# Order of ScalarE's and VectorE's work around N in a group-norm, attention and convolution kernel

### What does this kernel compute?

```python
def reference(x, W_qkv, b_qkv, W_proj, b_proj, codebook, conv_bias):   # x: 16 images, 256 channels, 32 x 32
    def attention(x):                      # q = k = v = p, 8 heads of 32 channels
        p = einsum('oc,bchw->bohw', W_qkv, x) + b_qkv
        att = softmax(einsum('bhdn,bhen->bhde', p, p) * 1024 ** -0.5)
        return einsum('oc,bchw->bohw', W_proj, einsum('bhde,bhen->bhdn', att, p)) + b_proj
    x = x + attention(_gn(x))              # _gn: group norm, 32 groups
    x = x + depthwise_conv7x7(_gn(x))      # taps gathered from a codebook by a hash, with signs
    return x
```

### Which lines change?

ScalarE copies BT as soon as it is there, ahead of the normalisation of image i+2, and makes the first high half after the second copy of the Gram matrix. VectorE no longer makes one low half in front of the Gram copy and the other after the bias of the next step; it makes both after it has evicted N. Both transposes of an image are issued together, and the load stands ahead of them in the queue. GpSimd's fold waits for the bias instead of the low half. In step 0 N comes ahead of the Gram matrix of image 1, with other numbers of warm-up matmuls; half of the statistics of image 1 stand ahead of the first low parts, the second half of the Gram copy of image 0 stands after the statistics, and the codebook's stores stand earlier in the DMA queue, its gathers one half transpose later.

```diff
--- before.py
+++ after.py
@@ -341,20 +341,20 @@
                                        xs[:, h, :, :, :].rearrange("p k t q -> p (k t q)")).then_inc(xT_loaded, 16)
 
             def step(i, turn):
-                turn_round(i + 1, 1)
-                if not only(i, 0, B - 3, B - 2):
+                if not only(i, 0, B - 3):
                     load_later(i + 3, (turn + 3) % XBUFS)
-                if not only(i, B - 2):
-                    turn_round(i + 2, 0)
+                turn_round(i + 2, 0)
+                turn_round(i + 2, 1)
 
             load(2, 2)
             load(3, 3)
             turn_round(1, 0)
-            step(0, 0)
+            turn_round(1, 1)
             sp.wait_ge(book_cut, 1)
             for q in range(PARTS):
                 sp.dma_start(book_wide[q, :].rearrange("(k p j) -> p k j", k=COPIES, p=P),
                              book_parts[:, q, :].unsqueeze(1).to_broadcast([P, COPIES, BOOK // P])).then_inc(book_stored, 16)
+            step(0, 0)
             step(1, 1)
             sp.wait_ge(book_stored, PARTS * 16)
             sp.wait_ge(taps_zeroed, 1)
@@ -365,7 +365,7 @@
                                   [[TAP_W, KS], [-TAP_H, KS], [1, C]])
                     sp.dma_start(taps[q * TAPS + r * KS:q * TAPS + (r + 1) * KS, r + 1:r + 1 + KS, :], src)\
                       .then_inc(taps_gathered, 16)
-            for i in range(2, B - 1):
+            for i in range(2, B - 2):
                 step(i, i % XBUFS)
 
 
@@ -481,11 +481,11 @@
             with pool.Fori(1, B // 2 - 1) as it:
                 for u in range(2):
                     i = it * 2 + u
-                    pool.wait_ge(lo_out, i * CH + CH)
+                    pool.wait_ge(bias_ready, i + 1)
                     fold(i - 2, u)
                     power(i + 2)
                     parts(i + 2, u)
-            pool.wait_ge(lo_out, (B - 1) * CH)
+            pool.wait_ge(bias_ready, B - 1)
             fold(B - 4, 0)
             fold(B - 3, 1)
             fold(B - 2, 0)
@@ -601,17 +601,18 @@
                                          accum_out=ssum[:, h:h + 1]).then_inc(exp_done, 1)
                 copy_out(2)
                 copy_out(3)
-                if more:
+                if more and not only(i, 0):
                     copy_z(i + 1, 0)
+                act.wait_ge(bt_done, i + 1)
+                nc.scalar.activation(bt_sb, GB[:, :].rearrange("p (h c) -> p h c", h=CH), ACT.Copy).then_inc(bt_out, 1)
+                if only(i, 0):
+                    copy_z(1, 0)
                 if further:
                     normalise(i + 2, far, 0)
-                act.wait_ge(bt_done, i + 1)
-                nc.scalar.activation(bt_sb, GB[:, :].rearrange("p (h c) -> p h c", h=CH), ACT.Copy).then_inc(bt_out, 1)
-                if further:
-                    split_hi(i + 2, far, 0)
                 if more:
                     copy_z(i + 1, 1)
                 if further:
+                    split_hi(i + 2, far, 0)
                     normalise(i + 2, far, 1)
                     split_hi(i + 2, far, 1)
                 keep_aw(i)
@@ -798,8 +799,6 @@
                     ins = V.scalar_tensor_tensor(bias[own, :, own], w_rows[own, turn % 2, :, :], N / 2.0,
                                                  wcol[own, :].unsqueeze(2).to_broadcast([HEAD, CH, HEAD]), ALU.mult, ALU.mult)
                 ins.then_inc(bias_ready, 1)
-                if more and not only(i, 0):
-                    split_lo(i + 1, nxt, 1)
                 if further and not only(i, 0):
                     dve.wait_ge(x_loaded[far], loads_until(cycle, turn, 2) * 16)
                     sums = image_sums(far, QUARTERS)
@@ -839,8 +838,6 @@
                 ins.then_inc(w_att_ready, 1)
                 dve.wait_ge(w_att_ready, i + 1)
                 V.tensor_reduce(aw, w_att, AX.X, ALU.add).then_inc(aw_ready, 1)
-                if further:
-                    split_lo(i + 2, far, 0)
                 if more:
                     half_gram(i + 1, 1)
                 if not only(i, 0, 1):
@@ -853,6 +850,9 @@
                     ins = V.scalar_tensor_tensor(nT[:, m, d:d + P], ident[:, :], sd[:, turn, m:m + 1],
                                                  SN[:, m * C + d:m * C + d + P], ALU.mult, ALU.add)
                 ins.then_inc(n_out, 1)
+                if further:
+                    split_lo(i + 2, far, 0)
+                    split_lo(i + 2, far, 1)
 
             dve.wait_ge(fixed_ready, 1)
             for h in range(CH):
@@ -862,13 +862,14 @@
             dve.wait_ge(consts_loaded, N_CONST * 16)
             image_norm(0, 0)
             weight_parts(V, Chain(dve, wq_link, 2 * (PARTS - 1)), wqT_parts, wqT_sb, wrest[0:2], wq_ready)
+            dve.wait_ge(x_loaded[1], 16)
+            image_sums(1, QUARTERS[:2])
             for n in range(4):
                 first_split_lo(n)
-            dve.wait_ge(x_loaded[1], 16)
-            sums = image_sums(1, QUARTERS)
-            for h in range(CH):
-                half_gram(0, h)
+            sums = image_sums(1, QUARTERS[2:])
+            half_gram(0, 0)
             group_stats(1, sums)
+            half_gram(0, 1)
             steps(dve, step)
 
 
@@ -1010,7 +1011,9 @@
                 for j in range(1, 4):
                     x1(j)
                 if only(i, 0):
-                    warm_up(WARM_UP[1])
+                    warm_up(WARM_UP[0])
+                    pe.wait_ge(exp_done, 1)
+                    warm_up(2)
                 if more and not only(i, 0):
                     gram_half(i + 1, 0)
 
@@ -1018,9 +1021,7 @@
                 for h in range(CH):
                     ins = T.matmul(GB[:, h * C:(h + 1) * C], att[:, h, :], wpT_sb[:, h, :], start=True, stop=True)
                 ins.then_inc(bt_done, 1)
-                if only(i, 0):
-                    gram_half(1, 0)
-                if more:
+                if more and not only(i, 0):
                     gram_half(i + 1, 1)
 
                 pe.wait_ge(bt_out, i + 1)
@@ -1029,6 +1030,10 @@
                         ins = T.matmul(SN[:, m * C:(m + 1) * C], wq_sb[:, k, m * P:(m + 1) * P], bt_sb[:, k, :],
                                        start=(k == 0), stop=(k == CH - 1))
                 ins.then_inc(n_done, 1)
+                if only(i, 0):
+                    warm_up(WARM_UP[2])
+                    gram_half(1, 0)
+                    gram_half(1, 1)
 
             pe.wait_ge(consts_loaded, N_CONST * 16)
             pe.wait_ge(fixed_ready, 1)
```

### What did one profiled run look like?

The page is one execution under the profiler, slowest core; times in us unless marked ns, Lnnn a source line. Parts: engine busy times, 40 slices in busy tenths (PEclk is TensorE's granted clock), DMA queues, the critical chain, the costliest instruction groups (busy, mean ns, idle before and its releaser), DMA issues.

```text
span 505.1 us, 10092 instructions
## 1 busy us (share of the span) xinstructions
PE 460.6 (91%) x3162; PEld 397.3 (79%) x3162; DVE 422.0 (84%) x1102; ACT 335.3 (66%) x824; POOL 171.7 (34%) x181
## 2 busy tenths in 40 slices
PE   2849989989889988989999999989999999999995
PEld 2637768767766766776687788989999999999994
DVE  4787888878877887887898656799999999999894
ACT  1345756775676567567766466778888888788850
POOL 4210143234314323431443336606153333426020
PEclk9978999999999999999999999999999999999998
DMA  7643574446545544654444000244436172543445
GB/s 225 196 85 57 142 169 84 126 125 134 117 125 127 96 117 122 136 113 125 126 84 80 5 17 23 56 114 117 124 104 179 59 217 79 151 112 116 115 133 138
DMA packets 115339, 57.74 MB, mean 114 GB/s; under 512 B 74546, under 2 KB 109054, under 8 KB 115294
## 3 DMA queue, kind: packets, MB, share of 16 engines
q1 hardware_dynamic: 115308, 57.37, 45.3%
HBM read 24.69 MB, written 17.05 MB: 83 GB/s over the span
## 4 chain that ended last, share of the span: by engine, by line
PE 40%; DVE 22%; issue 15%; POOL 10%; ACT 6%; DMA 3%; SPq 2%; DVEq 0%; POOLq 0%; ACTq 0%
PE bank L1073 11%; PE bank L1075 10%; PE bank L1074 10%; POOL band L453 5%; PE bank L979 3%; POOL columns_room L430 3%; DVE bn L690 3%; DVE band L734 3%; ACT band L534 3%; PE bank L924 2%; DVE bias L798 2%; DVE squares L718 1%; DVE nt_room L853 1%; DVE yT L897 1%; ACT band L552 1%
## 5 line engine op out<-in xcount | busy, mean ns | idle before, releaser
L552 ACT ACTIVATE band<-bank,edge 128x192 f32<-128x192 f32 x488 | 153.6, 530 | 31.8 <-PE bank L1075 26.4
L1073 PE MATMUL bank<-yT,band 128*128 (+1 forms) x512 | 104.2, 285 | 1.3 <-DVE nt_room L895 1.3
L504 POOL TENSOR_TENSOR yT<-yT,soft_room 128x2048 f32 (+3 forms) x20 | 67.6, 3391 | 104.4 <-DMA soft_room<-shift_rows 103.7
L453 POOL TENSOR_TENSOR band<-band 128x1024 f32<-128x1024 f32 (+2 forms) x45 | 61.7, 1372 | 111.0 <-DVE band L734 94.2
L1075 PE MATMUL bank<-yT,band 128*128 (+1 forms) x512 | 99.1, 275 | 0.0
L1074 PE MATMUL bank<-yT,band 128*128 (+1 forms) x512 | 95.7, 269 | 0.0
L979 PE MATMUL bank<-nt_room,yT 128*128 128x256 f32 x384 | 86.8, 380 | 0.0
L1073 PEld LDWEIGHTS bank<-yT,band 128*128 128x128 f32 x512 | 77.6, 192 | 3.2 <-issue 1.7
L979 PEld LDWEIGHTS bank<-nt_room,yT 128*128 128x128 f32 x384 | 72.2, 190 | 9.2
L1074 PEld LDWEIGHTS bank<-yT,band 128*128 128x128 f32 x512 | 77.8, 192 | 0.0
L1075 PEld LDWEIGHTS bank<-yT,band 128*128 128x128 f32 x512 | 77.8, 192 | 0.0
(11 more groups left out here) (113 smaller groups left out, 643.7 us busy)
## 6 DMA issues: line engine op xcount, KB each, us to landing
out<-yT SPq DMA_DIRECT2D x15, 1024.0 KB, 5.8
yT<-in_x SPq DMA_DIRECT2D x11, 1024.0 KB, 5.4
band<-in_x SPq DMA_DIRECT2D x4, 1024.0 KB, 5.4
weights<-table_rows SPq DMA_DIRECT2D x16, 256.0 KB, 3.3
soft_room<-shift_rows SPq DMA_DIRECT2D x16, 128.0 KB, 6.1
yT<-in_x SPq DMA_DIRECT2D x2, 512.0 KB, 4.2
out<-yT SPq DMA_DIRECT2D x2, 512.0 KB, 3.8
band<-band SPq DMA_TRANSPOSE x30, 4.3
```

The lines of the kernel that those rows point to most:

```text
L453: ins = pool.tensor_tensor(sq[u][:, :, 0:half_rows], sq[u][:, :, 0:half_rows], sq[u][:, :, half_rows:2 * half_rows], ALU.add)
L504: return pool.tensor_tensor(own, own, shifts[:, u, chans, images].rearrange("p c b -> p b c").unsqueeze(3) .to_broadcast([P, images.stop - ...
L552: ins = nc.scalar.activation(dst, src, ACT.Copy, scale=keep)
L1073: T.matmul(dst[:, c, :, :], band[:, par, CB + ch, :], src, start=True, stop=False)
```

### How fast was the old version?

| | |
|---|---|
| median of 3 runs | 509.27 us (507.63 to 510.01) |
| profiled execution: time; span | 506.93 us; 505.1 us |
| granted TensorE clock, mean | 0.987 of full speed |
| PE busy | 460.6 us (91%) |
| DVE busy | 422.0 us (84%) |
| ACT busy | 335.3 us (66%) |
| POOL busy | 171.7 us (34%) |
| chain that ended last | PE 40%, DVE 22%, issue 15%, POOL 10%, ACT 6% |

### What was expected?

The prediction took the loop over VectorE to close each step, TensorE being nearly full. It summed 0.5 us for each of 13 steps (6.5 us) and 1 us in step 0 to 7.5 us: 502 us, range 498 to 507.

### What happened to the run time?

The changed kernel takes 495.02 us, the median of four runs (494.37 to 497.53), against 508.45 us (507.20 to 510.01) for the kernel before.

A forecast was written before the change was run, and what follows sets the result against it.

The forecast's parts named there:

- the mechanism: In each step, the Gram copy and N's eviction fill VectorE's 1.23 us idle wait for the first high half.
- the gain of one step of the loop: Steps of the image loop: 0.5 us saved in each of 13 steps, 6.5 us together.
- the sum of 7.5 us: Whole kernel: 6.5 us from 13 steps plus 1 us from step 0, convolution unchanged.
- An early N alone: TensorE in each step: copying BT first frees N about 1.2 us earlier, which alone does not shorten the step.
- chain of times: VectorE in one step: second low half at about 148.2, bias about 149.5, statistics about 151.1 instead of 151.76.
- Step 0: Start of the loop: N no longer stands behind 5.75 us of Gram matmuls, image 1's statistics end sooner; 1 us saved.
- The rival: Each step: late high halves make VectorE's second low half delay the bias, 0.5 us lost, 516 us; slower: 0.07.

### Why was the prediction right in kind and too small in size?

The forecast was 502 us with a range of 498 to 507, faster with a chance of 0.82. The direction and the mechanism were right. The step that failed is the gain of one step of the loop, which was put at 0.5 us and measured 0.92; the sum of 7.5 us was therefore too small, and 495.02 us lies below the range.

**The main cause.** VectorE and ScalarE form a loop that sets the length of a step: statistics, softmax, the columns (the factors for the next normalisation), two Gram copies, the eviction of N (the product that ends TensorE's part of a step), the low halves and the bias. In the kernel before, VectorE stood idle for 1.23 us in each step, waiting for the first high half (the half-precision part that ScalarE makes of an image to come), and the second Gram copy and N's eviction stood behind that wait. The change puts them into it, and brings N early enough to be evicted there by copying BT, N's input, sooner. A step fell from 17.37 to 16.45 us. It takes both orders: with ScalarE's new order alone the kernel took 506.31 us against 507.64 (a step of 17.16 us), and with the whole change except ScalarE's order from step 1 on it took 508.80 us (a step of 17.59 us). Within that rest of the change no run separates VectorE's order from the orders of the DMA queue and of GpSimd; in the steps compared TensorE waits for no transpose in either kernel.

**An early N alone doesn't shorten the step.** The prediction said that freeing N by 1.2 us gains nothing while VectorE's loop closes the step. That holds to within 0.2 us: with ScalarE's order alone N started without a wait, and TensorE then waited 1.44 us ahead of U, the first product of the next step, instead. The 0.21 us that this order saved come from the first high half, which ends 0.2 us sooner.

**The gain of a step was the term that was mis-sized.** The prediction took 0.5 us for each of 13 steps; the undisturbed steps of the loop gained 0.91 to 0.95 us. Over 13 steps that is about 5.5 us of the 5.9 us by which the sum fell short. Its chain of times was sound, but rounded: it gave the statistics at 151.1 us instead of 151.76, a gain of 0.66, where its own terms (the second low half at 148.2, 1.23 for it, and 2.74 less 1.23 from the bias to the statistics) add up to 150.94, a gain of 0.82. The 0.5 was a shading of that with no row behind it. The columns of that step start here in the kernel before (timeline, VectorE):

```profile
143.29 0.16 DVE L711 TENSOR_TENSOR columns_room<-columns_room,back_t 128x2 f32<-128x2 f32 x1
```

From there to the second low half the prediction's chain has 4.91 us, and from that to the statistics 2.74; in the changed kernel, with the columns at 136.66, the low half at 141.57 and the statistics at 144.31, both are the same. So the way from the columns to the statistics shrank from 8.47 to 7.65 us, 0.82 in all. Another 0.1 us came between statistics and columns, where one addition of the softmax took 0.60 instead of 0.72 us, beside GpSimd's fold in both kernels; in steps without a fold it takes 0.42.

**Step 0 came out near its size, for a reason that was told only in part, and partly by luck.** The prediction took 1 us. At the columns of image 3 the changed kernel is 1.76 us ahead, of which one step's gain is 0.92. With TensorE's old step 0 put back into the changed kernel, the statistics of step 1 started 3.1 us later, 0.8 of it ahead of the edit, and the columns of image 3 came at 57.85 us, later than in the kernel before (56.49). So TensorE's new order brings over 2 us there, and the other changes of the start, without it, cost more than they save; about 1 us is what is left of the two. N first also keeps the Gram matmuls at the full clock: 3.20 us at 1.00, against 5.50 us at 0.56 after 3.91 us of idle time with the old order put back, and 5.75 us at 0.55 in the kernel before (windows view):

```profile
36.50:42.30 5.80, 5.77 (x17) 2.29 (x17) 2.59 (x16) 2.14 (x4) 1.86 (x6) 0.55 0.00 0
```

The prediction took the 5.75 us of those matmuls as they stood and did not ask at which clock they ran.

**Two gains were left out of the sum.** The first is the DMA queue. In the kernel before, twelve gathers of the taps were issued ahead of a half transpose, which left the queue at 67.65 us; moving them behind it in the kernel before took 0.95 us off the time between the columns of image 4 and those of image 5. The timeline of the kernel before, the DMA queue's engine and TensorE:

```profile
62.65 4.96 SPq L366 DMA_DIRECT2D taps<-book_wide  x12
67.65 1.80 SPq L340 DMA_TRANSPOSE band<-band  x1
```

```profile
71.99 1.90 PE L935 MATMUL bank<-band 128*128 128x512 f16 x8 [1.33 <-DMA band<-band]
```

The second is the end of the image part: 1.10 us from the last columns to the first convolution matmul. In the kernel before, N waited 1.04 us there for the copy of BT; in the changed kernel neither N nor U behind it waits. This takes both orders too: with ScalarE's new order alone N no longer waited, but U waited 1.23 us for VectorE's Gram copy, and only 0.20 us was gained. TensorE in the kernel before, with ScalarE's order alone, and in the changed kernel (timelines):

```profile
267.84 2.00 PE L1029 MATMUL bank<-band,weights 128*128 128x256 f32 x8 [1.04 <-ACT band L609]
```

```profile
269.34 1.99 PE L998 MATMUL bank<-weights,band 128*128 128x256 f32 x8 [1.23 <-DVE band L749]
```

```profile
257.39 1.97 PE L998 MATMUL bank<-weights,band 128*128 128x256 f32 x8
```

**One loss was not foreseen.** Steps 4 to 11 are a loop of four steps taken twice. At its back branch VectorE sat idle with no releaser, 1.25 us in the kernel before and 1.93 us in the changed one:

```profile
167.72 0.16 DVE L772 TENSOR_REDUCE columns_room<-bank 128x2 f32<-128x6 f32 x1 [1.25 <-issue]
```

```profile
161.17 0.16 DVE L773 TENSOR_REDUCE columns_room<-bank 128x2 f32<-128x6 f32 x1 [1.93 <-issue]
```

In the changed kernel TensorE then waited 2.72 us for the softmax, and the four matmuls of BT behind that took 2.08 us instead of 1.13, at a lower clock (timeline and windows view):

```profile
170.09 2.08 PE L1022 MATMUL bank<-weights,soft_room 128*128 128x256 f32 x4 [2.72 <-DVE soft_room L821]
```

```profile
170.00:175.80 5.80, 5.71 (x30) 4.07 (x31) 3.53 (x21) 4.05 (x7) 1.57 (x6) 0.73 0.05 19
```

The two intervals between columns there took 18.67 and 17.56 us where 16.45 is usual, against 18.78 and 17.39 before, so the gain of two steps, about 1.9 us, is lost. About 1.1 us of that goes with the low clock: with TensorE's old step 0 put back, where the clock stayed at 1.00, the second of these intervals took 16.46 us. The Trainium skill (Runtime: NRT & Kernel Launch, Instruction fetch mechanics) says that a taken branch to a target outside the instruction window stops the engine until the target is fetched. The idle time without a releaser at the branch agrees with that, 1.25 and 1.93 us; no run here isolates the fetch. In the other runs this idle time lay between 0.68 us (the kernel before with ScalarE's new order) and 1.83 us (the changed kernel with TensorE's old step 0); why it differs so stays open.

Put together: 13 intervals of 0.92 us are 12.0; with 0.95 for the transpose, 1.90 lost at the branch, 0.39 at the start and 1.10 at the end that makes 12.5, against 12.33 us measured at the first convolution matmul. The medians lie 13.4 us apart because the profiled run of the kernel before, 506.93 us, was quicker than its median.

**The rival didn't come about.** The way to the other side was that late high halves would hold up VectorE's second low half by more than is saved. VectorE does wait there, but only about 0.25 us in each step.

### What carries over to other kernels?

When several engines meet in a loop, follow one instruction of the loop from step to step, and ask which engine's order closes it; a wait that is freed on another engine only moves (here from N to U). Reordering one engine can be worth nothing, or a loss, until its partner's order fits: here 0.21 us saved and 0.22 lost apart, and 0.92 us saved together. When a sum has been worked out from rows, add it up unrounded and take it as it stands (here 0.82 us, of which 0.5 was kept and 0.92 measured), and look besides at the places that differ from the usual step: the first steps, the last ones, a branch, and a DMA queue in which small transfers stand ahead of a needed one.

### What did the hardware show that was not expected?

TensorE's clock fell in the middle of the image part, where TensorE is nearly always busy. In the changed kernel a wait of 2.72 us ahead of the four matmuls of BT was followed by a stretch of 5.80 us at a mean granted clock of 0.73. With TensorE's old step 0 put back, a wait of 2.63 us at the same place was followed by 1.00:

```profile
173.13 1.13 PE L1020 MATMUL bank<-weights,soft_room 128*128 128x256 f32 x4 [2.63 <-DVE soft_room L821]
```

```profile
172.80:178.50 5.70, 5.37 (x37) 4.32 (x38) 4.77 (x26) 4.87 (x8) 1.81 (x6) 1.00 0.11 46
```

The interval with the fall was 17.56 us, the one without it 16.46. Two waits of nearly the same length ended differently; what decides between them is not settled here.
